# Two-layer graph network on one core: the node update moved into the turns of the last edge pass, and index loads in pieces

## The chip, the cores and the metric

One core of a Trainium2 chip runs the whole program. The metric is the device time of one execution in microseconds (us), lower is better. Engines: PE (TensorE matmul; PEld is its weight load), DVE (VectorE), ACT (ScalarE), POOL (GpSimd), and SP (SyncE), which here only issues transfers. ACT and POOL issue transfers too. PSUM has eight banks, `banks[0]` to `banks[7]`; the rest of the fast memory is SBUF.

## The reference, cut to what matters

6250 nodes with 128 features, 100000 edges sorted by `dst`, 32 attributes on each edge.

```python
def sage(x, W, b, R):                 # layer 0: twice, hidden width 16
    agg = segment_sum(x[src], dst); deg = segment_sum(1, dst)
    return (agg / max(deg, 1)) @ W + b + x @ R
x = layernorm(x + sage(relu(sage(x, W1, b1, R1)), W2, b2, R2))

h   = concat([x[src], edge_attr]) @ W1 + b1            # layer 1: [100000, 256]
h   = gelu(layernorm(h, g1, be1))
agg = segment_sum(h @ W2 + b2, dst)
u   = gelu(layernorm(concat([x, agg]) @ Wu + bu, gu, beu))
out = layernorm(x + (u + x))
```

The last two lines are the node update: they need a node's sum over all its edges, and nothing of other nodes.

## The kernel before

The nodes are 49 tiles of 128 (`NT`), the edges 98 groups of 1024 (`NG`). Five stages follow each other, each in a block that begins when the one before has ended on all engines.

**Preparation** (lines 195 to 592). SP loads the `dst` numbers (`dgi`, one row for each group), then `dst` and `src` again by columns (`dcol`, `scol`), then the weights of layer 1. ACT's queue loads the node features `x` in four parts at the same time. DVE waits for `dgi` (`s_dg`), takes maxima, waits for all columns (`s_col`), and works out for each group the first node, and for each edge its distance from that (`relg`). POOL clears `sums` and part of `table`. PE turns the results over, takes the positions of the blocks (`s_pos`), averages the weights, and then goes through the 49 tiles of `x` four at a time (`turn`, `products`). DVE splits these into a table in three bf16 parts (`split_parts`), which SP stores.

**Two edge passes of layer 0** with `hidden_stage` between them, and **`x1_stage`**, which makes the layer-1 table `tab3` (578 floats for each node) and copies the degrees into a row `degrow`. The change leaves them alone, but for where the degrees go.

**The last edge pass, `sum_pass1`.** A turn `k` of 49 takes two groups, `u` = 0 and 1; group `g = 2k + u`. All engines run the same loop:

- POOL gathers the 1024 table rows of a group with eight indirect transfers (`gather`, line 649).
- DVE, in `vector_step(k, u)`: adds the sums of group `g - 3` to the node sums (`add_sums`, line 1390), builds the one-hot columns of `g - 1` (`hot_columns`, 1396), adds the gathered rows of `g` to PE's edge products (`add_rows`, 1342; four additions, each for two of eight banks' halves), inverts deviations (`invert`), and takes variances of `g` between the scalings of `g - 1` (`variances`, `scale_rows`, 1356).
- PE, in the same step: the edge products of `g` (1252; the later ones wait for `add_rows`), the turning of the next group's attributes (`turn_edges`, 1240), and the sums of `g - 2` (`sum_group`, 1264, 32 instructions), into `banks[5]` for `u` = 0 and `banks[6]` for `u` = 1.
- ACT: copies the turned attributes to SBUF (`keep_turned`, 1295), Gelu of `g - 1` (1308), and a square root (1300). Gelu and square root each load their table.

Since `dst` is sorted, the sums of a tile are complete some turns after its edges came by. `end_round` then clears semaphores. The pass would run again if a group spanned 128 nodes or more (`turnsi`).

**`update_stage`.** All 49 tiles, in batches of four: four matmuls of a tile (degree, `x1T`, two halves of `sums`: lines 1482, 1483, 1485), after four filler matmuls for each batch (1477). Then moments on DVE (1493, 1499), a power on POOL (1561), scaling (1514), Gelu, a second normalization, the store.

Lines that the trace names: 390 `dgf` from `dgi`; 393 first use of the columns; 319 POOL clears `sums`; 401 `relg`; 875 first instruction of the first edge pass.

Of the kernel before, what the change touches and what calls it, by code (L numbers as in the profile page):

```python
# [34 lines left out]
P = 128  # L35
G = 8
# [9 lines left out]
def gnn(nc, x, src, dst, ea, A, out):  # L46
# [25 lines left out]
    KZ = HZ + H0 + 1  # L72

# [26 lines left out]
    tab2 = nc.dram_tensor("tab_h", (NP, TW), bf16, kind="Internal").ap()  # L100
    tab3 = nc.dram_tensor("tab_x1", (NP, RW), f32, kind="Internal").ap()

    ctx = ExitStack()
    with ctx:
# [99 lines left out]
        with ExitStack() as tmp:  # L204
            def ts_(name, shape, dt=f32):
# [20 lines left out]
            nones = ts_("nones", [1, P])  # L226
            W1a, W1b, W1c = ts_("W1a", [C, H1]), ts_("W1b", [P, H1]), ts_("W1c", [C, H1])
# [7 lines left out]
             s_xT, s_xTsb, s_p, s_read, s_tab, s_st, s_lof, s_posd) = (sem("p_" + a) for a in (  # L235
                 "dg col w wr wc idx id const zero pad dup sel v max gm rel cm cs lc rows relT relsb lcT lcsb bb pos cent "
                 "avg fold tr trsb prod xT xTsb p read tab st lof posd").split())
            s_x = [sem(f"p_x{u}") for u in range(len(XPART))]
            TBANK, PBANK = (1, 2), (0, 3)
            with nc.Block() as block:  # L240
                @block.sync
                def _(sp):
                    sp.dma_start(dgi[0:NG - 1, :], dst[0:(NG - 1) * GE].rearrange("(g e) -> g e", e=GE)).then_inc(s_dg, 16)
                    sp.dma_start(dgi[NG - 1:NG, :], dst[LAST:E][None, :]).then_inc(s_dg, 16)
                    for to, of in ((dcol, dst), (scol, src)):
                        sp.dma_start(to[:, 0:NBLK - 1, :], of[EA:EA + (NBLK - 1) * BR * P].rearrange(
                            "(k r e) -> r k e", k=NBLK - 1, e=P)).then_inc(s_col, 16)
                        first = EA + (NBLK - 1) * BR * P
                        sp.dma_start(to[0:LASTC, NBLK - 1, :],
                                     of[first:first + LASTC * P].rearrange("(r e) -> r e", e=P)).then_inc(s_col, 16)  # L250

                        sp.dma_start(to[LASTC:BR, NBLK - 1, :],
                                     of[E - P:E][None, :].broadcast_to((BR - LASTC, P))).then_inc(s_col, 16)
# [23 lines left out]
                def _(pool):  # L277
# [6 lines left out]
                    nc.gpsimd.iota(pidx[:], [[0, 1]], base=0, channel_multiplier=1)  # L284
                    nc.gpsimd.iota(ciota[:], [[1, B], [0, W]], base=0, channel_multiplier=0)
# [22 lines left out]

                    pool.wait_ge(s_const, 1)
                    pool.wait_ge(s_max, 1)  # L310
# [3 lines left out]
                    pool.wait_ge(s_lc, 1)  # L314
                    pool.wait_ge(s_dup, 1)
                    nc.gpsimd.tensor_copy(lof[:], loi[:]).then_inc(s_lof, 1)
                    nc.gpsimd.memset(table[:, :, ONE + 1:TW], 0.0)
                    nc.gpsimd.memset(table[:, :, ONE:ONE + 1], 1.0).then_inc(s_pad, 1)
                    nc.gpsimd.memset(sums[0:HZ, 0:2, :], 0.0)
                    for u in range(2):  # L320
                        nc.gpsimd.memset(counts[u][:, :, B * W:P], 0.0)

                @block.scalar
                def _(act):
                    act.dma_start(WR1[:, 0:H0], A["L0_W1"]).then_inc(s_wr, 16)
                    act.dma_start(WR1[:, H0:2 * H0], A["L0_R1"]).then_inc(s_wr, 16)
                    act.dma_start(b1b[:], A["L0_b1"][None, :].broadcast_to((P, H0))).then_inc(s_wr, 16)
                    act.wait_ge(s_pad, 1)
                    for b, part in enumerate(XPART):
                        if part[-1] < NT - 1:  # L330
                            act.dma_start(x1s[:, part[0]:part[-1] + 1, :],
                                          many(x, part[0], len(part))).then_inc(s_x[b], 16)
                        else:
                            act.dma_start(x1s[0:TAIL, NT - 1, :], x[N - TAIL:N, :]).then_inc(s_x[b], 16)
# [37 lines left out]
                def _(v):  # L372
# [129 lines left out]
                    for b in range(2, len(XPART)):  # L502
                        split_parts(v, b)

                @block.tensor
                def _(pe):
# [1147 lines left out]
```

## Time and profile before

| | us |
|---|---|
| median of 3 runs | 2096.69 (2087.87 to 2100.43) |
| the profiled execution, its own time | 2086.9 |
| its span, first to last instruction | 2085.1 |
| preparation, to the first instruction of the first edge pass | 97.4 |
| end of the last addition of the last edge pass | 1966.7 |
| first matmul of `update_stage` | 1970.4 |

Over the whole span PE is busy 75%, DVE 81%, ACT 59% and POOL 68%. No engine is full over the span, so each stage has to be read for itself: which wait ends last in it. A line of a timeline has the start, the busy time, engine, line and operation, and in brackets the idle time just before it and what ended that. The clock column of a stretch is the granted TensorE clock as a share of full speed: 0.50 is 1.2 GHz and 1.00 is 2.4 GHz. Sums of parts are made against the profiled execution's 2086.9, which lies 0.5% below the median.

### The profile page before, as it was taken

What the parts mean: (1) busy time and instruction counts of PE and PEld (TensorE: products, weight loads), DVE (VectorE), ACT (ScalarE), POOL (GpSimd) and SP (SyncE); (2) the same over time, 40 slices, a digit from 0 to 9 for tenths busy, and PEclk for the clock granted to TensorE, in tenths of its full rate; (3) what the DMA queues carried; (4) which work ended last, traced back from release to release, by engine and by line L of the source; (5) the groups of instructions that cost most, each with busy time, mean ns of one, the idle gap of its engine ahead of it and who ended that gap; (6) DMA issues with size and microseconds to landing.
All of it is one profiled execution on the core that took longest, in us unless ns stands there. A gap on an engine that the chain in (4) does not pass through costs nothing. (4 is left out here: it accounts for less than half of the span.)

```text
span 2085.1 us, 49867 instructions
## 1 busy us (share of the span) xinstructions
PE 1559.0 (75%) x14090; PEld 1176.3 (56%) x14090; DVE 1688.5 (81%) x6233; ACT 1235.3 (59%) x1892; POOL 1423.8 (68%) x1416
## 2 busy tenths in 40 slices
PE   0798888868888888564777777777777777777796
PEld 0565655546655565443656556656656655555574
DVE  2698999956999999556888888888888888888546
ACT  0398998946989899343555555555555545555313
POOL 2177777754777777557777777777777777777235
PEclk9899999986999999776888888888888888888868
DMA  3100001001000100134444444444444444444101
GB/s 105 17 14 13 14 14 16 14 12 23 14 15 14 16 14 14 36 111 127 130 124 131 130 125 131 129 125 128 130 126 129 126 129 130 125 131 130 43 16 47
DMA packets 121936, 157.43 MB, mean 76 GB/s; under 512 B 58985, under 2 KB 95038, under 8 KB 121760
## 3 DMA queue, kind: packets, MB, share of 16 engines
q0 software_dynamic: 53504, 124.22, 23.1%
q1 hardware_dynamic: 66132, 27.83, 5.1%
q10 hardware_dynamic: 2124, 3.22, 0.6%
q8 instruction: 88, 1.44, 0.3%
q14 instruction: 88, 0.72, 0.1%
HBM read 143.09 MB, written 12.06 MB: 74 GB/s over the span
## 5 line engine op out<-in xcount | busy, mean ns | idle before, releaser
L649 POOL DMA_INDIRECT rows<-tab_x,idx x784 | 753.7, 961 | 266.8 <-issue 237.5
L867 ACT CAST counts<-banks 128x600 bf16<-128x600 f32 x1080 | 628.1, 707 | 71.1 <-PE banks L836 68.4
L836 PE MATMUL banks<-comp_hot,lo_hot 128*128 128x300 bf16 x2160 | 459.2, 298 | 79.9 <-DVE comp_hot L876 61.5
L1252 PE MATMUL banks<-WQ,eaT 32*128 32x289 f32 x1568 | 237.6, 511 | 281.8 <-DVE s L1342 280.4
L876 DVE TENSOR_SCALAR comp_hot<-wide,comp 128x600 bf16<-128x600 f16 x1080 | 398.7, 369 | 0.3 <-issue 0.2
L649 POOL DMA_INDIRECT rows<-tab_p,idx x248 | 279.6, 1127 | 119.8 <-issue 75.3
L1342 DVE TENSOR_TENSOR s<-rows,banks 128x578 f32<-128x578 f32 x392 | 280.1, 752 | 73.5 <-DMA rows<-tab_x,idx 42.7
L1356 DVE SCALAR_TENSOR_TENSOR hid<-s,rstd,bank 128x256 f32<-128x256 f32 x784 | 337.3, 472 | 0.0
L649 POOL DMA_INDIRECT rows<-tab_h,idx x248 | 275.2, 1110 | 81.3 <-issue 75.3
L1252 PEld LDWEIGHTS banks<-WQ,eaT 32*128 32x128 f32 x1568 | 101.9, 203 | 371.4 <-DVE s L1342 357.4
L1308 ACT ACTIVATE hid<-hid 128x1024 f32<-128x1024 f32 x196 | 207.2, 1057 | 173.1 <-DVE hid L1356 173.1
L875 DVE TENSOR_SCALAR lo_hot<-iota,lo 128x128 bf16<-128x128 bf16 x1080 | 279.5, 259 | 15.3 <-issue 6.6
L795 PEld LDWEIGHTS bank<-table,counts 128*128 128x128 bf16 x5292 | 253.6, 97 | 59.1 <-ACT counts L867 2.5
L1264 PE MATMUL banks<-hot,hid 128*128 128x128 f32 x1568 | 270.1, 354 | 2.3 <-ACT hid L1308 2.3
L795 PE MATMUL bank<-table,counts 128*128 128x49 bf16 x5292 | 269.9, 184 | 2.3 <-DVE sumsb L885 2.3
L1264 PEld LDWEIGHTS banks<-hot,hid 128*128 128x128 f32 x1568 | 269.7, 272 | 2.5 <-ACT hid L1308 2.5
L836 PEld LDWEIGHTS banks<-comp_hot,lo_hot 128*128 128x128 bf16 x2160 | 130.6, 97 | 202.1 <-DVE comp_hot L876 136.5
L1295 ACT COPY eaT<-banks 128x256 f32<-128x256 f32 x98 | 36.5, 372 | 322.7 <-PE banks L1240 322.7
L1264 PE MATMUL bank<-hot,hid 128*128 128x128 f32 x1568 | 209.3, 299 | 2.4 <-ACT hid L1308 2.4
L1264 PEld LDWEIGHTS bank<-hot,hid 128*128 128x128 f32 x1568 | 205.7, 215 | 2.9 <-ACT hid L1308 2.5
L1396 DVE TENSOR_SCALAR hot<-iota,rel 128x128 f32<-128x128 bf16 x784 | 166.3, 298 | 0.0
L903 DVE TENSOR_SCALAR hot<-iota,rel 128x128 bf16<-128x128 bf16 x496 | 135.4, 276 | 0.0
(252 smaller groups left out, 1559.6 us busy)
## 6 DMA issues: line engine op xcount, KB each, us to landing
ebuf<-in_edge_attr SPq DMA_DIRECT2D x98, 128.0 KB
rows<-tab_x,idx POOLq DMA_INDIRECT x784
tab_x<-n_tab SPq DMA_DIRECT2D x12, 578.0 KB, 3.7
rows<-tab_p,idx POOLq DMA_INDIRECT x248, 2.5
rows<-tab_h,idx POOLq DMA_INDIRECT x248, 2.5
out<-n_y SPq DMA_DIRECT2D x12, 256.0 KB, 2.3
idx<-in_src SPq DMA_DIRECT2D x160, 4.0 KB
tab_p<-table SPq DMA_DIRECT2D x3, 256.0 KB, 3.2
```

The lines of the kernel that those rows point to most:

```text
L649: nc.gpsimd.indirect_dma_start(out=rows[u][:, j, :], out_offset=None, in_=table[:, :], in_offset=bass.IndirectOffsetOnAxis(ap=idx[u][:, j: ...
L795: last = nc.tensor.matmul(OUT[:, 0:TC], counts[s][:, a, :], table[:, a, 0:TC], start=a == 0, stop=a == NT - 1)
L836: last = nc.tensor.matmul(Z[slot][:, b * 512:b * 512 + HB], lo_hot[oh][:], comp_hot[oh][:, b * HB:(b + 1) * HB], start=True, stop=True)
L867: nc.scalar.copy(to.rearrange("p (b a) w -> p b a w", b=2), of.rearrange("p b (a w) -> p b a w", w=W)).then_inc(f_act, 1)
L875: nc.vector.tensor_scalar(lo_hot[slot][:], iota[:], lo[:, bass.ds(n, 1)], None, ALU.is_equal)
L876: nc.vector.tensor_scalar(comp_hot[slot][:], wide[:], comp[:, bass.ds(n, 1)], None, ALU.is_equal).then_inc(f_oh, 1)
L1252: nc.tensor.matmul(banks[QB[j % len(QB)]][:, 0:RW], eaT[u][q * EC:(q + 1) * EC, h, :], WQ[q * EC:(q + 1) * EC, :], start=True, stop=True). ...
L1264: last = nc.tensor.matmul(banks[AB[u]][:, h * WIN:(h + 1) * WIN], hid[u][:, j, h * P:(h + 1) * P], hot[u][:, j, :], start=j == 0, stop=j = ...
L1308: nc.scalar.activation(part, part, ACT.Gelu).then_inc(s_act, 1)
L1342: nc.vector.tensor_tensor(out=s[u][:, j:j + 2, :], in0=rows[u][:, j:j + 2, :], in1=pair[:, :, 0:RW], op=ALU.add).then_inc(s_s, 1)
L1356: last = nc.vector.scalar_tensor_tensor(out=hid[u][:, j, :], in0=s[u][:, j, 1:1 + H1], scalar=rstd[:, j:j + 1], in1=banks[BETA][:, 0:H1], ...
L1396: last = nc.vector.tensor_scalar(hot[u][:, j, :], iota[:], rel[:, bass.ds(g * G + j, 1)], None, ALU.is_equal)
```

## The change

Four things.

1. `update_stage` is gone. In turn `k` of the last pass, from `k = 3` on, tile `t = k - 3` is updated (46 tiles, 0 to 45), and tiles 46 to 48 follow after the pass as one batch. For each turn PE gets four matmuls (`update_products`) ahead of `sum_group` of `u` = 0, which wait for two new copies on ACT (`copy_tile`: 128x256 of `sums`, 128x128 of `x1T`); ACT gets also a square root, a Gelu and a final scaling; DVE nine small instructions, five in `u` = 0 and four in `u` = 1; SP a load of 128 degrees and a store of a tile of 64 KB.
2. `sum_group` of both `u` now writes `banks[5]` alone, and waits for the addition of the group before; `banks[6]` is the update's.
3. The pass runs again if a group needs a tile that is updated too early (`late`, added to `turnsi`).
4. In the preparation, index loads are cut into 96 + 1, 112 + 8 and 48 + 5 rows; `scol` goes first on ACT's queue; the loads of `x` go from ACT's queue to SP's, behind `dcol` and before the weights. POOL clears half of `sums` before its wait for DVE, DVE the other half. The copy `lof` goes from POOL to ACT. PE begins with the tiles of `x`, and takes positions, averages, turned weights and weight products between and behind them.

The diff, cut:

```diff
+            def load_columns(eng, to, of):
+                full = of[EA:EA + (NBLK - 1) * BR * P].rearrange("(k r e) -> r k e", k=NBLK - 1, e=P)
+                for a, b in ((0, 112), (112, BR)):
+                    eng.dma_start(to[a:b, 0:NBLK - 1, :], full[a:b]).then_inc(s_col, 16)
...
+                for a, b in ((0, 48), (48, LASTC)):
...
                 def _(sp):
-                    sp.dma_start(dgi[0:NG - 1, :], dst[0:(NG - 1) * GE].rearrange("(g e) -> g e", e=GE)).then_inc(s_dg, 16)
+                    for rows in (range(0, 96), range(96, NG - 1)):
+                        sp.dma_start(dgi[rows[0]:rows[-1] + 1, :], ...).then_inc(s_dg, 16)
                     sp.dma_start(dgi[NG - 1:NG, :], dst[LAST:E][None, :]).then_inc(s_dg, 16)
-                    for to, of in ((dcol, dst), (scol, src)):
...
+                    load_columns(sp, dcol, dst)
+                    sp.wait_ge(s_pad, 1)
+                    for b, part in enumerate(XPART):
+                            sp.dma_start(x1s[:, part[0]:part[-1] + 1, :], many(x, part[0], len(part))).then_inc(s_x[b], 16)
...
                 def _(pool):
+                    nc.gpsimd.memset(sums[0:HZ, 1, :], 0.0)
...
                     pool.wait_ge(s_max, 1)
...
-                    nc.gpsimd.tensor_copy(lof[:], loi[:]).then_inc(s_lof, 1)
-                    nc.gpsimd.memset(sums[0:HZ, 0:2, :], 0.0)
                 def _(act):
+                    load_columns(act, scol, src)
...
                 def _(v):
+                    nc.vector.memset(sums[0:HZ, 0, :], 0.0)
...
                 def _(pe):
                     for m in range(NBT):
                         turn(m)
+                        if m == 1:
+                            positions()
                         if m > 0:
                             products(m - 1)
+                        if m == 8:
+                            averages()
+                        if m == 10:
+                            turn_weights()
                     products(NBT - 1)
+                    weight_products()
```

The last pass:

```diff
                 def sum_group(pe, k, u):
-                    need(pe, s_add[u], k)
+                    need(pe, s_add[1 - u], k + u)
-                            last = nc.tensor.matmul(banks[AB[u]][:, h * WIN:(h + 1) * WIN],
+                            last = nc.tensor.matmul(banks[AB][:, h * WIN:(h + 1) * WIN],
...
+                def node_products(to, deg, x, sum_of):
+                    nc.tensor.matmul(to, deg, b2Wu[:], start=True, stop=False)
+                    nc.tensor.matmul(to, x, Wua[:], start=False, stop=False)
+                    for h in range(HH):
+                        last = nc.tensor.matmul(to, sum_of(h), W2Wu[:, h, :], start=False, stop=h == HH - 1)
+                    return last
+                def update_products(pe, t):
+                    pe.wait_ge(s_cp, t + 1)
+                    pe.wait_ge(s_deg, 16 * t + 16)
+                    need(pe, s_w1, t)
+                    node_products(nodes, degt[:], x1t[:], lambda h: sumT[:, h, :]).then_inc(s_A, 1)
+                def pe_turn(pe, k):
+                    for u in range(2):
+                        products(pe, k, u)
+                            turn_edges(pe, k + u, 1 - u)
+                        if u == 0 and not (first and k < LAGT):
+                            update_products(pe, k - LAGT)
+                            sum_group(pe, k - 1, u)
...
+                def copy_tile(act, t):
+                    act.wait_ge(s_add[1], t + 2)
+                    need(act, s_A, t)
+                    nc.scalar.copy(sumT[:], sums[:, :, bass.ds(t * P, P)])
+                    nc.scalar.copy(x1t[:], x1T[:, bass.ds(t, 1), :]...).then_inc(s_cp, 1)
+                def act_turn(act, k):
+                    for u in range(2):
+                            keep_turned(act, k + u, 1 - u)
+                        if u == 0 and begun:
+                            copy_tile(act, t)
+                        if u == 1 and older:
+                            normalized(act, t - 1)       # Identity, bias and scale from DVE
+                            gelu(act, k - 1 + u, 1 - u)
+                        if u == 1 and begun:
+                            node_gelu(act, t)
+                        deviation(act, k, u)
+                        if u == 0 and begun:
+                            node_deviation(act, t)       # square root
...
+                    def between():                       # vector_step, after two of the four additions
+                        if u == 0 and older:
+                            residual(v, t - 1)           # 2 * x1s + w, 128x128
+                        if u == 1 and begun:
+                            roots(v, t)                  # reciprocal, 128x2
+                    def later():
+                        if u == 1 and older:
+                            shift(v, t - 1)              # 128x1
+                        def piece():                     # n-th place among the variances
+                            if u == 0 and n == 0 and older: second_stats(v, t - 1)
+                            if u == 0 and n == 1 and older: second_moments(v, t - 1)
+                            if u == 0 and n == 2 and begun: first_stats(v, t)
+                            if u == 0 and n == 3 and begun: first_moments(v, t)
+                            if u == 1 and n == 0 and begun: by_gamma(v, t)
+                            if u == 1 and n == 1 and begun: plus_beta(v, t)
...
+                    @each(sp, NI - 1, LAGT + 2)          # SP
+                        for u in range(2):
+                            load(i, u, False)
+                            load_degrees(i - LAGT)       # waits for s_A of the tile before
+                            store(i - LAGT - 2)
...
-        update_stage()
```

The batch of three after the pass: PE's products of the three tiles, three `bn_stats`, four `bn_aggr`, a power on POOL, scaling, `beu` added on DVE, Gelu, residual, three `bn_stats` and three `bn_aggr`, a power, the shift, three scalings on ACT, two stores.

## Rows read from the trace of the kernel before

**Rows 1.** Stretches: busy us (count) by engine, PEclk, DMA share, GB/s
```profile
0.00:52.00 52.00, 0.81 (x4) 0.37 (x4) 14.28 (x15) 2.23 (x4) 15.12 (x27) 1.00 0.39 105
1100.00:1900.00 800.00, 586.53 (x3895) 476.31 (x3894) 697.92 (x2025) 416.22 (x467) 598.90 (x624) 0.83 0.47 128
```
**Rows 2.** Groups by line, 1100 to 1900: busy us, mean ns, idle before
```profile
L649 POOL DMA_INDIRECT rows<-tab_x,idx x624 | 600.2, 962 | 201.4 <-issue 188.6 <-DVE s L1342 6.7 <-DMA idx<-in_src 6.1
```
**Rows 3.** Waits, 1100 to 1900: us in total, times, longest us
```profile
DVE sums L1390 <- PE banks L1264: 37.8, 38, 1.6
DVE s L1342 <- DMA rows<-tab_x,idx: 22.8, 34, 2.9
```
**Rows 4.** Timeline of one turn of the last pass, from 1316.76
```profile
1316.76 0.41 DVE L1390 TENSOR_TENSOR sums<-sums,bank 128x256 f32 x1
...
1319.02 1.42 DVE L1342 TENSOR_TENSOR s<-rows,banks 128x578 f32<-128x578 f32 x2 [0.26 <-DMA rows<-tab_x,idx]
...
1319.83 2.00 PE L1252 MATMUL banks<-WQ,eaT 32*128 32x289 f32 x8 [3.25 <-DVE s L1342]
...
1322.25 5.83 PE L1264 MATMUL banks<-hot,hid 128*128 128x128 f32 x32
...
1322.49 0.37 ACT L1295 COPY eaT<-banks 128x256 f32<-128x256 f32 x1 [2.94 <-PE banks L1240]
...
1328.21 0.42 DVE L1390 TENSOR_TENSOR sums<-sums,banks 128x256 f32 x1 [1.38 <-PE banks L1264]
...
1332.56 3.74 PE L1264 MATMUL bank<-hot,hid 128*128 128x128 f32 x32
...
1337.17 0.41 DVE L1390 TENSOR_TENSOR sums<-sums,bank 128x256 f32 x1
```
**Rows 5.** Stretches of that turn, PE alone: busy us (count), PEclk, DMA share, GB/s
```profile
1326.00:1326.50 0.50, 0.50 (x4) 0.50 0.34 65
...
1327.00:1327.50 0.50, 0.50 (x7) 1.00 0.25 78
```
**Rows 6.** Timeline, end of the last pass and `update_stage`
```profile
1966.30 0.42 DVE L1390 TENSOR_TENSOR sums<-sums,bank 128x256 f32 x1 [4.78 <-PE bank L1264]
...
1970.39 1.03 PE L1477 MATMUL bank<-iota 128*128 128x512 bf16 x2 [4.22 <-PEq L624]
...
1974.50 0.79 PE L1482 MATMUL banks<-b2Wu,degrow 1*128 1x128 f32 x2
...
1976.80 0.79 PE L1482 MATMUL banks<-b2Wu,degrow 1*128 1x128 f32 x2
...
2017.24 0.48 PE L1482 MATMUL banks<-b2Wu,degrow 1*128 1x128 f32 x2
...
2018.51 0.48 PE L1482 MATMUL banks<-b2Wu,degrow 1*128 1x128 f32 x2
```
**Rows 7.** Groups by line in `update_stage`: busy us, mean ns, idle before
```profile
L1514 DVE SCALAR_TENSOR_TENSOR n_w<-banks,n_rs,gub 128x128 f32<-128x128 f32 x49 | 13.5, 337 | 3.6 <-POOL n_sh L1568 3.6
L1493 DVE BATCH_NORM_STATS2 n_sta<-banks 128x6 f32<-128x128 f32 x49 | 11.0, 285 | 46.8 <-PE banks L1485 46.8
L1499 DVE BATCH_NORM_AGGREGATE n_ag<-n_sta 128x2 f32<-128x6 f32 x49 | 4.8, 158 | 1.5 <-issue 0.2
L1561 POOL TENSOR_TENSOR n_rs<-n_ve,halfs 128x4 f32<-128x4 f32 x4 | 4.1, 1029 | 39.9 <-DVE n_ve L1545 39.9
```
**Rows 8.** Timeline, preparation
```profile
27.56 0.69 DVE L390 CAST p_dgf<-p_dgi 98x1024 f32<-98x1024 int32 x1 [25.23 <-DMA p_dgi<-in_dst]
...
40.56 0.49 DVE L393 CAST p_dcf<-p_dcol 120x640 f32<-120x640 int32 x1 [11.05 <-DMA p_scol<-in_src]
...
43.10 10.89 POOL L319 MEMSET sums<- 64x12800 f32 x1
43.22 11.33 DVE L401 TENSOR_SCALAR p_relg<-p_dgf,p_gmin 98x1024 f32<-98x1024 f32 x1
...
97.40 0.26 DVE L875 TENSOR_SCALAR lo_hot<-iota,lo 128x128 bf16<-128x128 bf16 x1 [3.14 <-PEq L240]
```
**Rows 9.** A stretch of the preparation: busy by engine, PEclk, DMA share, GB/s
```profile
16.00:18.00 2.00, 0.00 (x0) 0.00 (x0) 0.00 (x0) 0.00 (x0) 0.00 (x0) 1.00 0.07 26
```

More of the change, by code:

```diff
@@ L564, in products, with positions @@
                         last.then_inc(s_p, 1)
-                    pe.wait_ge(s_posd, 1)
+                    def positions():
+                        pe.wait_ge(s_cs, 1)
+                        pe.wait_ge(s_bb, 1)
+                        for k in range(NBLK):
+                            to = banks[0][0:B * W, POS.start + k * LB:POS.start + (k + 1) * LB]
+                            nc.tensor.matmul(to, which[:, :, :].rearrange("r c w -> r (c w)"), starts[:, k, :], start=True,
+                                             stop=False)
+                            last = nc.tensor.matmul(to, nones[:, 0:B * W], bb[:, k * LB:(k + 1) * LB], start=False, stop=True)
+                        last.then_inc(s_pos, 1)
@@ L1371, in variances @@
                     scale(range(0, 2))
+                    pieces[0]()
                     v.wait_ge(s_c, 3 * g + 1)
@@ L1374, in variances @@
                     scale(range(2, 4))
+                    pieces[1]()
                     v.wait_ge(s_c, 3 * g + 2)
@@ L1400, in vector_step, with by_gamma, plus_beta @@
+                def by_gamma(v, t):
+                    v.wait_ge(s_rs, t + 1)
+                    nc.vector.scalar_tensor_tensor(out=w[:], in0=nodes, scalar=rs[:, 0:1], in1=gub[:],
+                                                   op0=ALU.mult, op1=ALU.mult).then_inc(s_w1, 1)
+                def plus_beta(v, t):
+                    v.wait_ge(s_w1, t + 1)
+                    nc.vector.tensor_tensor(out=w[:], in0=w[:], in1=banks[CONST][:, BEU], op=ALU.add).then_inc(s_w, 1)
                 def vector_step(v, k, u):
-                    start = isinstance(k, int) and k < 2
@@ L1404, in vector_step @@
-                    has = lambda n: not start or 2 * k + u >= n
+                    first = isinstance(k, int)
+                    has = lambda n: not first or 2 * k + u >= n
+                    t = k - LAGT
+                    begun, older = not first or t >= 0, not first or t >= 1
                     if has(3):
@@ new lines, in _ @@
+                    v.wait_ge(s_y, left + 1)
+                    nc.vector.scalar_tensor_tensor(out=u23[:], in0=x1s[:, LASTS[0]:LASTS[0] + n, :], scalar=2.0, in1=w3[:],
+                                                   op0=ALU.mult, op1=ALU.add).then_inc(e_v, 1)
+                    v.wait_ge(e_v, 3)
+                    for k in range(n):
+                        last = nc.vector.bn_stats(st4[:, k, :], u23[:, k, :])
+                    last.then_inc(e_v, 1)
+                    v.wait_ge(e_v, 4)
```

542 lines of the change are left out of this document (280 added, 262 removed).

## The prediction

> **What bounds the kernel now.** First the page's slices, then each stage by its own view. In the last pass no engine is full: of 800 us DVE is busy 698, PE 587, POOL 599 [rows 1]. The groups by line show why POOL sets the pace all the same: its 624 gathers take 600.2 us, and the 201.4 us between them are 0.32 us before each one, with next to nothing that waits for another engine [rows 2]. Sixteen gathers of a turn are 16 x 1.284 = 20.5 us, and a turn takes 800/39 = 20.5. The reader is to see that a gap after each instruction of a chain is part of that chain.
>
> The waits of DVE show how near the second bound is. In 39 turns it waits 22.8 us for gathered rows, 0.58 a turn, and 37.8 us for PE's sums, 0.97 a turn [rows 3]. The first is the slack of a second loop, from DVE to PE to DVE. One turn shows it [rows 4]: the half with `u` = 0 begins at 1316.76; the first addition starts at 1319.02 (0.26 of that waits for rows, so 2.0 without); PE resumes 0.81 later at 1319.83, has the attributes turned when ACT's copy starts at 1322.49, and runs the sums until 1328.08; DVE, idle for 1.38, goes on at 1328.21. The half with `u` = 1 takes 8.96, to 1337.17, and there PE ends its sums at 1336.30, before DVE needs them. So what is put on PE between 1319.83 and 1328.08, or on DVE in `u` = 1, lengthens the turn once 0.58 us is used up; what DVE does in `u` = 0 after its first addition, up to 1.4 us, is free.
>
> PE's clock belongs to this. The sums of `u` = 0 take 5.83, those of `u` = 1 3.74, with 32 instructions each [rows 4]. At 1326.0 the granted clock is 0.50 (1.2 GHz), with four instructions in half a microsecond, at 1327.0 it is 1.00 with seven [rows 5]; before it fell PE had stood idle for about 2.8 of the 3.25 us that it waited for DVE [rows 4].
>
> The other two stages: from the end of the last addition at 1966.72 to the span's end at 2085.1 are 118.4 us, of which the update's matmuls begin at 1970.39 [rows 6]. The preparation ends at 97.40; DVE waits 25.2 us for `dgi`, 11.05 more for the columns, and then stands 11.33 us in `relg` while POOL clears `sums` for 10.89 [rows 8].
>
> **The change, part by part.**
>
> *Preparation.* Columns are in use at 40.56 [rows 8]. Index loads are 1.0 MB; at the mean rate of the first 52 us, 105 GB/s [rows 1], they take 9.5 us, and with some 2 us to start and land they are there at 12 rather than 40.6, now that `x` queues behind them: 28 us. The wait in `relg` goes, since POOL's half of the clearing (5.4 us) falls into the time in which DVE waits for `dgi`: some 10 us. Work that moves: half of the clearing on DVE, 5 us by POOL's rate, lies beside PE's positions and first tiles; weights now come behind `x`, and I take 2 us for that; weight products are now behind the last tile on PE, 2 us, but beside the store of the table. PE's other order (the tiles no longer wait for positions and averages) may give up to 10; I count 5. 28 + 10 - 2 + 5 = 41, bounds 22 and 46. The low one: the stall goes, and only the 11.05 us of waiting for columns with it.
>
> Why `dgi` comes so late is in [rows 9]: from 16 to 18 us the DMA share is 0.07, a sixteenth, at 26 GB/s, though 388 KB were asked for at 0.8 us. The Trainium skill, "DMA: Bandwidth & Descriptors", section "Why a DMA increments its semaphore by 16 and not by 1", says that a transfer runs on the largest number of engines up to 16 that divides its row count: 97 rows run on one, 96 on all 16. The row agrees. By that page alone 96 rows would land in about 3 us and the gain be some 4 us more, 45 (an estimate from the page).
>
> *`update_stage` and the tail.* Off the path go the 114.7 us from 1970.39 to the end [rows 6]. On it comes the batch of three, after the last addition: PE 3 x 1.28 = 3.8 (tiles at the high clock: 2018.51 - 2017.24 [rows 6]); on DVE six statistics and seven aggregates of at most 0.285 and 0.158 [rows 7], 2.8, and three scalings of 0.34, with four more small ones 2.5; two powers of 1.03 on POOL [rows 7]; ACT some 2; ten handovers of 0.1; store and end 4 (estimates from the same stage). That is 18.2. 23 more semaphores to clear add about 1.2. Net -95, give or take 4.
>
> *The turns*, 46 of them with an update. In `u` = 0 PE now waits after the turned attributes until ACT has copied them and then a tile: ACT starts at 1322.49, and its copy of 128x256 takes 0.37 [rows 4]. The two new copies are of 128x256 and 128x128 and are not in the trace; by that row they are at most 0.37 each, and overlapped not under 0.3 together. With two handovers PE stands 1.0 us (0.7 to 1.2). Then four matmuls: 2.30 a tile at the low clock, 1.28 at the high one [rows 6]. The clock is low there today, so 2.1. The sums follow: at least 3.74, at most the 5.83 of today [rows 4]. I take 4.2: the update's matmuls now fill part of the stretch at the low clock. Counted from the start of the half: 2.0 + 0.81 + 2.62 + 1.0 + 2.1 + 4.2 + 0.13 = 12.9, less some overlap 12.7. DVE's new work in this half (residual, two statistics, two aggregates, about 1.0 [rows 7]) lies inside that.
>
> In `u` = 1 DVE gets `by_gamma` (0.25 to 0.34 [rows 7]), `plus_beta` of the same size, and two of under 0.2: 0.8, so 8.96 + 0.8 = 9.75. A turn is then 12.7 + 9.75 = 22.45, that is 1.95 more than 20.5, and 46 x 1.95 = +90. Bounds: with both new pieces at the high clock 11.5 + 9.75 = 21.3 (+37); with 2.3 and 5.83 14.7 + 9.75 = 24.4 (+180).
>
> *At nothing.* One sum bank for two: the addition that `sum_group` now waits for is the first thing DVE does in the half, 5.5 us before the sums start (1316.76 against 1322.25 [rows 4]); if DVE came later, PE's sums and all that queues behind them would wait for it. ACT's new square root and Gelu stand beside their like, so no table is loaded more often, and ACT idles 2.94 us [rows 4] each half. SP: two issues and a wait for `s_A` of the tile before, which is a turn old; behind it queue the next index and attribute loads. POOL: nothing in the turns. The store of 64 KB and 512 B of degrees are small beside 128 GB/s x 20.5 us = 2.6 MB [rows 1].
>
> *Sum:* 2086.9 - 41 - 95 + 90 = 2041. The median of the runs is 0.47% above the profiled execution, so 2050 is the forecast beside 2096.7.
>
> **Rivals.** *POOL stays the bound.* If PE does not drop to the low clock, the halves are 10.5 and 9.75 and POOL's 20.5 hides the update: 2086.9 - 136 = 1951, scaled 1960. Against it: PE's idle time before `u` = 0, after which it already runs low, grows by the 0.8 us of `u` = 1. For it: the update's matmuls fill a part of the turn.
>
> *The update costs the turn more than the old stage did.* PE, in `u` = 0, at the low clock through update and sums: 24.4 a turn, +180, 2131, scaled 2141: slower. It decides from +136/46 = 3.0 us a turn on (slower by over 1% from 3.4). For it: longer idle time, and a new wait in the middle of PE's work. The Trainium skill, "TensorE: Matmul & The Clock Gate", section "HAM oscillation — how this bites in real kernels", speaks for it: waits between short bursts of matmuls bring the clock down again each time. Against it: today the clock rises within the sums in this half.
>
> *The loads gain little.* With `x` and weights in one queue PE's `averages` wait for weights: preparation gains 15, 2067, scaled 2077: within 1%. Against it: SP was held up by `dgi` on few engines, which goes.
>
> *The pass runs twice* if `late` is set: +1000. In the reference's inputs the nearest group keeps 125 nodes' distance; under 1%.
>
> **How the numbers follow.** Forecast (a turn of 21.6 to 23.2) 0.50, POOL the bound or nearly 0.15, a turn of 23.2 to 24.0 or poor loads 0.22, a turn over 24.0 0.12, twice 0.01. The range takes the first three but for the ends: 1985 to 2110; the likeliest alone 2010 to 2080. About 1% is what a measurement tells from no change: faster by that 0.68, within it 0.19, slower 0.13.
>
> **What would show it.** In the profile after: a turn, from one line of `add_sums` to the next but one, of 22 to 23; DVE's wait for the sums of `u` = 0 near 2.5 and that for rows gone; POOL waiting for `add_rows`; a gap of 1 us on PE between the turned attributes and the update. The first edge pass begins near 56, and 22 to 24 us lie behind the last addition of the turns. The forecast is wrong if PE's sums of `u` = 0 take 3.7 or over 6, or if `dgi` still lands after 15 us.

## The result, and the profile after

The changed kernel takes 2120.4 us (median of 16 runs) where the kernel before takes 2099.6 (16 runs beside them): a ratio of 1.0093, with a 95% interval of 1.0066 to 1.012. It is slower by 0.9%; 2050 was forecast. Its profiled execution took 2127.9 us, with a span of 2125.7.

The stages of the two profiled executions, from the starts of the instructions that separate them:

| stage, us | before | after | difference | forecast |
|---|---|---|---|---|
| preparation, to the first edge pass | 97.4 | 66.9 | -30.5 | -41 |
| from there to the first row addition of the last pass | 853.0 | 862.5 | +9.5 | 0 |
| last pass, to the end of its last addition | 1016.3 | 1169.9 | +153.6 | +90 |
| from there to the end of the span | 118.4 | 26.4 | -92.0 | -95 |

The differences add up to +40.6, as the spans do. Both ends came near the forecast; the turns did not. The stretch 1100 to 1900 of the changed kernel, first busy us (count) by engine in the order PE, PEld, DVE, ACT, POOL, with PEclk, DMA share and GB/s:

```profile
1100.00:1900.00 800.00, 574.16 (x3620) 459.53 (x3622) 641.93 (x2049) 401.50 (x569) 513.05 (x535) 0.79 0.43 113
```

Its waits in that stretch (us in total, times, longest us), and in the last fence a line of the kernel before that [rows 3] lacks, the wait for the other bank of its sums:

```profile
DVE sums L1545 <- PE banks L1344: 137.1, 33, 4.2
...
POOL rows L695 <- DVE s L1493: 125.9, 34, 4.1
...
PE bank L1351 <- ACT n_x1t L1420: 38.5, 33, 1.2
```

```profile
DVE sums L1390 <- PE bank L1264: 13.1, 17, 1.2
```

Against [rows 1, 3] every engine is less busy: VectorE's wait for sums, in the kernel before 37.8 for one bank and 13.1 for the other, went from 50.9 to 137.1 us, its wait for gathered rows is no longer among the waits, and POOL, which set the pace [rows 2], now waits 125.9 us for VectorE. So the bound moved from the gathers to the loop from VectorE to PE and back. One turn shows where, in the timeline of the changed kernel:

```profile
1513.91 0.41 DVE L1545 TENSOR_TENSOR sums<-sums,banks 128x256 f32 x1
...
1515.81 1.41 DVE L1493 TENSOR_TENSOR s<-rows,banks 128x578 f32<-128x578 f32 x2
...
1516.61 2.00 PE L1332 MATMUL banks<-WQ,eaT 32*128 32x289 f32 x8 [3.40 <-DVE s L1493]
...
1519.26 0.37 ACT L1400 COPY eaT<-banks 128x256 f32<-128x256 f32 x1 [2.37 <-PE banks L1320]
1519.53 0.41 ACT L1419 COPY n_sumT<-sums 128x256 f32 x1
...
1519.84 0.30 ACT L1420 COPY n_x1t<-x1T 128x128 f32 x1
...
1520.43 0.76 PE L1351 MATMUL bank<-b2Wu,n_degt 1*128 1x128 f32 x2 [1.21 <-ACT n_x1t L1420]
...
1522.56 5.65 PE L1344 MATMUL banks<-hot,hid 128*128 128x128 f32 x32
...
1528.35 0.42 DVE L1545 TENSOR_TENSOR sums<-sums,banks 128x256 f32 x1 [4.16 <-PE banks L1344]
```

The half with `u` = 0 takes 14.4 us (1513.91 to 1528.35), the other half 9.5, a turn 23.9, in every turn counted below within 0.12 us. PE alone in half microseconds of that turn (busy us and count, PEclk, DMA share, GB/s), and in the second fence of the turn of the kernel before in [rows 4, 5]:

```profile
1516.00:1516.50 0.50, 0.00 (x0) 0.82 0.67 198
1516.50:1517.00 0.50, 0.39 (x2) 0.50 0.57 134
1526.00:1526.50 0.50, 0.50 (x4) 0.50 0.60 213
1526.50:1527.00 0.50, 0.50 (x6) 0.94 0.01 0
```

```profile
1319.50:1320.00 0.50, 0.17 (x2) 0.81 0.04 9
...
1326.50:1327.00 0.50, 0.50 (x6) 0.86 0.64 176
```

The granted clock falls to 0.50 (1.2 GHz) 0.3 us before PE resumes after 3.40 us without work and rises again near 1526.5, 9.9 us after it resumed. In that turn of the kernel before this was 6.8 us (1319.83 to about 1326.6 [rows 4]). Edge products, transposes, update and most of the sums run at half speed.

The turn of [rows 4] is one of several kinds. In the kernel before the stretch at the low clock falls now into one half of a turn and now into the other: over the middle 39 turns the sums of `u` = 0 took 3.74 to 6.20 us, 5.48 in the mean, and those of `u` = 1 3.74 to 5.53, 4.40 in the mean. The line below is one of `u` = 1 (timeline of the kernel before). In the changed kernel they take 5.64 to 5.74 and 3.74 in every turn.

```profile
1394.81 5.37 PE L1264 MATMUL bank<-hot,hid 128*128 128x128 f32 x32
```

### The profile page after: what moved, and what is told of

Read it like the earlier page. It is cut to its first block and busy times, and to the rows that moved or that the text cites. A ratio compares the mean times of both kernels' runs of the same rounds, so it can differ in the third digit from the quotient of the medians.

```text
span 2125.7 us, 50793 instructions
## 1 busy us (share of the span) xinstructions
PE 1581.7 (74%) x14038; PEld 1198.7 (56%) x14038; DVE 1692.1 (80%) x6391; ACT 1266.9 (60%) x2062; POOL 1383.1 (65%) x1375
## 5 line engine op out<-in xcount | busy, mean ns | idle before, releaser
L1344 PE MATMUL banks<-hot,hid 128*128 128x128 f32 x3136 | 464.2, 319 | 3.7 <-ACT hid L1413 3.7
L1344 PEld LDWEIGHTS banks<-hot,hid 128*128 128x128 f32 x3136 | 460.4, 237 | 4.5 <-ACT hid L1413 4.1
L1332 PE MATMUL banks<-WQ,eaT 32*128 32x289 f32 x1568 | 244.2, 535 | 283.4 <-DVE s L1493 282.0
L695 POOL DMA_INDIRECT rows<-tab_h,idx x248 | 283.7, 1144 | 80.8 <-issue 75.3
L1332 PEld LDWEIGHTS banks<-WQ,eaT 32*128 32x128 f32 x1568 | 109.4, 215 | 368.1 <-DVE s L1493 354.1
L1545 DVE TENSOR_TENSOR sums<-sums,banks 128x256 f32 x98 | 40.8, 417 | 199.4 <-PE banks L1344 199.4
```

The costliest lines, as they stand in the source:

```text
L695: nc.gpsimd.indirect_dma_start(out=rows[u][:, j, :], out_offset=None, in_=table[:, :], in_offset=bass.IndirectOffsetOnAxis(ap=idx[u][:, j: ...
L1332: nc.tensor.matmul(banks[QB[j % len(QB)]][:, 0:RW], eaT[u][q * EC:(q + 1) * EC, h, :], WQ[q * EC:(q + 1) * EC, :], start=True, stop=True). ...
L1344: last = nc.tensor.matmul(banks[AB][:, h * WIN:(h + 1) * WIN], hid[u][:, j, h * P:(h + 1) * P], hot[u][:, j, :], start=j == 0, stop=j == G ...
```

## Experiments

Turns are given as the mean over 44 turns, from the starts of `add_sums` (the sixth to the fifth from last, of 98); a turn takes 20.56 us in the kernel before and 23.90 in the changed kernel. Ratios are to runs of the kernel before on the same chip, with 95% intervals.

**The two halves of the change apart.** The new preparation in front of the old pass and update stage; and the old preparation in front of the new pass.

> The kernel before with the new preparation alone (loads in pieces, its order of work, the clearing on other engines); last edge pass and update stage as before. If the preparation's gain is what the profile of the changed kernel shows at its end (97.40 to 66.93 us), the first edge pass starts near 67 us and the time falls by 25 to 31 us, a ratio of 0.985 to 0.988. Rival: the gain is partly given back later, since the changed kernel's two edge passes and the node stage behind them took 9.5 us more; then the fall is 15 to 21 us, and the stretch from the first edge pass to the first row addition of the last pass is again near 862 us in place of 853.

> The kernel before with the new last edge pass and its update in the turns; preparation as before. If the two halves of the change only add up, it is slower than before by some 55 to 62 us (153.6 more in the pass, 92 less behind it): 2150 to 2160 us, a ratio near 1.027. Rival: the length of a turn hangs on something the new preparation set (where memory lies, when the pass begins against the clock); then the turn is not 23.9 us and the ratio is well off 1.027.

The preparation alone: 2057.3 us, ratio 0.9806 (0.9752 to 0.9859), turn 20.58. The pass alone: 2164.8 us, ratio 1.0294 (1.0225 to 1.0364), turn 23.90. The product of the two ratios is 1.0094: the halves add up, and all the loss is in the turns. By the medians the preparation gains 40 us (2057.3 against 2097.3; the interval is 30 to 52), more than the 30.5 of the profiled executions. A reason is in the profile of the second kernel. First the start of its first edge pass (timeline), then ten microseconds of the same code in it and, in the last fence, in the kernel before (columns as above):

```profile
113.66 0.26 DVE L884 TENSOR_SCALAR lo_hot<-iota,lo 128x128 bf16<-128x128 bf16 x1 [3.17 <-PEq L242]
```

```profile
80.00:90.00 10.00, 10.00 (x51) 10.00 (x51) 3.25 (x8) 2.33 (x4) 0.00 (x0) 0.50 0.13 20
```

```profile
80.00:90.00 10.00, 10.00 (x95) 10.00 (x93) 5.72 (x17) 3.97 (x7) 0.00 (x0) 1.00 0.21 32
```

The same old preparation ended at 97.4 us [rows 8] with the clock at 1.00, and at 113.7 with 0.50. In the three further runs below that keep it, it ended at 113.2 (e8), 112.4 (e10) and 112.2 (e12). The profiled execution of before was the quick case. Nor are the 9.5 us in the middle shown to be an effect of the change: the stretch took 852.4 us in e1, 853.4 in e3, 857.6 in e4 and 859.6 in e2, and 859.2, 848.8 and 849.7 in e8, e10 and e12, where its code is the old one.

**The hole closed.** ScalarE copies the tile before the turned attributes:

```
 act_turn, u == 0:
+    copy_tile(act, t)
     keep_turned(act, k + u, 1 - u)
-    copy_tile(act, t)
```

> The changed kernel with one reordering on ACT: in u=0 the two copies for the update go ahead of the copy of the turned edges, so that PE finds them ready and the hole of 1.2 us ahead of the update's products closes. Theory (work in line): what stands between PE's resumption and the sums sets the turn, so it shrinks by 1.0 to 1.2 us, 46 to 55 us in all, to about 2070. Rival (clock): the sums only start sooner at the low clock, which rises 9.9 us after PE resumes in any case; then sums of u=0 grow from 5.7 to 6.5 us or more and the turn shrinks by 0.6 us or less, under 28 us in all.

2040.5 us, ratio 0.973 (0.9675 to 0.9785), turn 22.14: 1.76 less than 23.90, outside both expectations. That is more than the hole of 1.21, and the rival's premise is wrong: the clock does not rise 9.9 us after PE resumes in any case. In the first turn below (timeline; then PE alone, as above) PE has stood idle for 3.40 us, as in the changed kernel, and the clock rises near 1497.8, 6.9 us after PE resumed, close to the kernel before; the sums take 4.78. In the next turn they take 6.01. These two kinds alternate, and the mean is 5.35, against 5.67 in the changed kernel.

```profile
1490.92 2.00 PE L1332 MATMUL banks<-WQ,eaT 32*128 32x289 f32 x8 [3.40 <-DVE s L1493]
...
1494.78 1.06 PE L1354 MATMUL bank<-W2Wu,n_sumT 128*128 128x128 f32 x4
...
1495.63 4.78 PE L1344 MATMUL banks<-hot,hid 128*128 128x128 f32 x32
...
1516.94 6.01 PE L1344 MATMUL banks<-hot,hid 128*128 128x128 f32 x32
```

```profile
1497.50:1498.00 0.50, 0.50 (x5) 0.69 0.76 166
```

**The update in PE's idle time, first try.** Four turns behind instead of three, and the products between the fourth and the fifth edge product, where PE waits for VectorE:

```
-LAGT = 3
+LAGT = 4
 products, u == 0:  for j in range(G):
+    if j == G // 2: update_products(pe, k - LAGT)
```

> The changed kernel with the update four turns behind (the last four tiles as a batch), its two copies ahead of the copy of the turned edges on ACT, and its four products on PE between the fourth and the fifth of u=0's edge products, where PE idles 3.4 us for VectorE. Theory (work in line): nothing of the update is left between PE's resumption and the sums, so the turn falls from 23.9 to 20.5 us or below and the time to 1950 to 1980. Rival (the update's share on VectorE and ScalarE sets the turn, 16 small instructions): the turn stays above 22 us and the time above 2030. Rival (clock): products in the gap raise the clock earlier in the turn, the sums of u=0 take under 4.5 us and the turn falls below 20 us, with a time under 1950.

2054.5 us, ratio 0.9794 (0.9739 to 0.9849), turn 22.35. The number lies where the first rival put it, but not for the rival's reason. Waits of this kernel, 1100 to 1900:

```profile
DVE s L1496 <- PE banks L1334: 87.1, 61, 3.3
...
PE bank L1353 <- ACT n_x1t L1423: 84.4, 33, 3.1
```

The copies stand on ScalarE behind a Gelu, a table load of 1.28 us and a square root; PE, in order, holds the fifth edge product until they come, and VectorE waits for that product instead of for the sums. The wait was moved, not removed; that it is the copies' place on ScalarE and not the new work there or on VectorE is what the next run shows.

**The update in PE's idle time, with its data ready.** The copies are made a turn earlier, and the degrees are loaded ahead of the second half's loads:

```
-if u == 0 and begun: copy_tile(act, t)
+if u == 1 and not last turn: copy_tile(act, t + 1)
 load(i, 0, False)
+load_degrees(i - LAGT)
 load(i, 1, False)
-load_degrees(i - LAGT)
```

> As e4_gap_lag4, with the two copies on ScalarE made in u=1 of the turn before and the degrees loaded earlier, so that nothing but PE's own order holds the update's products: they start as soon as the fourth edge product of u=0 is done. In e4 they started 2.9 us later, behind two table loads of ScalarE, and pushed the fifth product by 2 us. Theory (work in line): the update then lies whole in PE's idle time and the turn falls from 22.35 to 20.5 us or a little under, the time to 1945 to 1975. Rival (VectorE's new instructions set the turn once PE does not): it stays above 21.5 us, the time above 2000.

1965.7 us, ratio 0.9407 (0.9354 to 0.9461), turn 20.54: as expected of work in line. The update starts as the fourth product is done and ends before VectorE lets PE go on. The stretch 1100 to 1900, then the timeline of one turn:

```profile
1100.00:1900.00 800.00, 627.41 (x4206) 521.04 (x4206) 746.01 (x2374) 466.11 (x662) 598.89 (x624) 0.83 0.48 132
```

```profile
1510.34 0.42 DVE L1548 TENSOR_TENSOR sums<-sums,banks 128x256 f32 x1 [0.28 <-PE banks L1346]
...
1510.73 0.38 PE L1353 MATMUL bank<-b2Wu,n_degt 1*128 1x128 f32 x2
...
1513.05 1.42 PE L1334 MATMUL banks<-WQ,eaT 32*128 32x289 f32 x8 [1.08 <-DVE s L1496]
```

POOL is at 598.89 us with 624 gathers, the numbers of [rows 1]: the gathers set the turn again, and VectorE carries the update's work (746 us against 698) inside it.

**The clock alone.** The changed kernel in its own order, with products that nobody reads in PE's idle time:

```
 products, u == 0:  for j in range(G):
+    if j == G // 2:
+        need(pe, s_w1, k - LAGT)
+        for _ in range(10): matmul(banks[NODE][:, C:4 * C], iota, iota x3)
```

> The changed kernel with ten products of 384 columns that nobody reads, on PE between the fourth and the fifth of u=0's edge products, where it idles some 3.4 us; the order of the rest is unchanged. Theory (clock): most of the 3.4 us that a turn grew by is the low clock, under which edge products (2.00 us), update (2.1 us) and most of the sums (5.7 us) run; if the fillers keep the high clock, these take about 1.4, 1.1 and 3.8 us and the turn falls to 20 to 21.5 us, the time by 110 to 170 us. Rival (order alone, the hole and the chain of copies on ScalarE, or VectorE's new instructions, set the turn): the turn stays above 23 us, within 40 us of the changed kernel, or the time gets longer where the fillers delay the fifth product.

1978.1 us, ratio 0.9473 (0.9406 to 0.9541), turn 20.72, as the first expectation has it. Nothing was taken out and the hole is still there; the timeline of one turn, and PE alone in two microseconds of it (1503 and 1507):

```profile
1501.21 1.80 PE L1332 MATMUL bank<-iota 128*128 128x384 bf16 x10
...
1506.38 0.45 PE L1356 MATMUL bank<-b2Wu,n_degt 1*128 1x128 f32 x2 [1.15 <-ACT n_x1t L1425]
...
1507.53 3.74 PE L1349 MATMUL banks<-hot,hid 128*128 128x128 f32 x32
```

```profile
1503.00:1504.00 1.00, 0.58 (x5) 1.00 0.62 156
...
1507.00:1508.00 1.00, 1.00 (x11) 1.00 0.32 111
```

With the clock at 1.00 edge products take 1.42, the update starts its sums 1.15 us after it began (2.13 before), the sums take 3.74, 3.88 in the mean of the turns. 3.2 of the 3.34 us that a turn had grown are given back by the clock alone, down to what the gathers take.

**The update's products alone.** In the kernel before, with one bank for the sums; first the bank by itself, then the products.

```
-AB = (5, 6)
+AB = (5, 5)
 sum_group:
-    need(pe, s_add[u], k)
+    need(pe, s_add[1 - u], k + u)
```

> The kernel before with one bank for the sums of both halves of a turn, as the changed kernel has it; nothing else. If the second bank was not needed, the turn stays at 20.5 us and the ratio is 1.000 within its interval. Rival (part of the longer turn is the lost bank, since sums of one half must wait until VectorE has added the other's): the turn grows by 0.5 to 2 us, the time by 25 to 90 us.

2098.4 us, ratio 1.0024 (0.9987 to 1.0061), turn 20.59. The second bank was not needed.

```
 turn_edges(pe, k + u, 1 - u)
+if u == 0: four products of the update's shapes into bank 6
 sum_group(pe, k - 1, u)
```

> As e8_one_bank, with the update's four products alone put into each turn of the last edge pass, where the changed kernel has them (behind u=0's edge products and transposes, ahead of its sums), from data that is ready, into a bank that nobody reads; the update stage stays, so the work is extra. It measures what PE's part of the update costs by itself, with no copies, no hole and nothing new on VectorE and ScalarE. Theory (work on PE at the low clock sets the turn): 22.0 to 22.3 us a turn as in e3, where the hole was closed; the time 70 to 85 us over before. Rival (VectorE's and ScalarE's 16 new instructions carry part of it): the turn stays under 21.3 us, the time less than 40 us over before.

2148.6 us, ratio 1.0249 (1.0178 to 1.0319), turn 21.65: between the two expectations. PE's products by themselves cost 1.06 us a turn. The sums behind them took 5.09 us in the mean; the timeline of three turns:

```profile
1483.83 5.68 PE L1264 MATMUL banks<-hot,hid 128*128 128x128 f32 x32
...
1506.02 4.86 PE L1264 MATMUL banks<-hot,hid 128*128 128x128 f32 x32
...
1527.43 4.42 PE L1264 MATMUL banks<-hot,hid 128*128 128x128 f32 x32
```

The hole with the slower work behind it costs the 1.76 us between e3 and the changed kernel. The 0.49 us from 21.65 to the 22.14 of e3 would be the copies and the new work on VectorE and ScalarE; that is a difference of two kernels, and no run shows it by itself.

**Was POOL the bound before?** The fillers in the old pass, nothing of the update in it:

```
 products, u == 0:  for j in range(G):
+    if j == G // 2:
+        for _ in range(10): matmul(banks[6][:, 0:3 * P], iota, iota x3)
```

> As e8_one_bank (the kernel before with one bank for its sums), with the fillers of e5 in u=0 of every turn and nothing of the update. Theory (POOL's 16 gathers of 1.284 us set the old turn, the sums at the low clock are hidden under them): the sums of u=0 fall from 5.8 to 3.8 us and the turn stays at 20.4 to 20.6 us, the time within 1% of before. Rival (the loop over PE and VectorE sets the old turn): it falls by 1 to 2 us and the time by 45 to 95 us.

2099.5 us, ratio 0.999 (0.9947 to 1.0034), turn 20.66. PE's sums of `u` = 0 took 3.94 in the mean, in place of 5.48, and nothing came of it. The low clock fell into the other half instead (5.19 in place of 4.40), so this run alone does not free PE's loop of it. That the gathers set the turn is shown by their own line (1100 to 1900): of the 200.1 us between them only 8.8 wait for a load and 7.9 for VectorE, and 16 x (601.2 + 200.1) / 620 are 20.68 us, the turn.

```profile
L649 POOL DMA_INDIRECT rows<-tab_x,idx x620 | 601.2, 970 | 200.1 <-issue 183.3 <-DMA idx<-in_src 8.8 <-DVE s L1346 7.9
```

**The preparation's clock.** In the changed kernel PE ran the node tiles at 1.2 GHz, 2.45 us a group of four, where [rows 8]'s execution had 1.28. Three tries: the narrow products for positions behind the transposes of the sixth group (on e1); behind the last group (on e6, with half of the semaphores at the end cleared by ScalarE); and that with fillers. In all three PE waits for `s_bb` ahead of the first products, as the positions had done.

```
 for m in range(NBT): turn(m)
-    if m == 1: positions()
+    if m == 5: positions()       # e7; e9: behind the loop
     if m > 0: products(m - 1)
+    if m == 1: pe.wait_ge(s_bb, 1), in e11 behind ten products of 256 columns, bf16
+    if 0 < m < 10: two products of 256 columns, bf16   # e11 alone
```

> As e1_prep_only, with the narrow products for the positions (10 products of 12 columns, 2.9 us) moved from the second to the sixth of PE's groups of node tiles. In e1 and in the changed kernel PE ran from 28 to 64 us at 1.2 GHz, and a group of four tiles took 2.45 us; in the profile of the kernel before, the same groups took 1.28 us at 2.4 GHz. Theory (the clock falls in those narrow products and the following work never raises it): with wide work from the start the clock stays high, a group takes 1.28 us and the first edge pass starts 10 to 14 us sooner, near 55 us. Rival (it falls anyhow): the first edge pass starts at 66 to 69 us as in e1.

> As e6_gap_ready, with two more edits. In the preparation the narrow products for the positions go behind the last group of node tiles (in e7, where they stood after the fifth group, the clock was high for 25 to 33 us, a group took 1.28 us, and it fell in those products). Theory (they bring the clock down): it stays high to the end of the groups, each takes 1.28 us and the first edge pass starts at 50 to 54 us. Rival (it falls after some 10 us of the groups themselves): 58 to 61 us as in e7. And the clearing of 47 semaphores at the end of the pass is shared between VectorE and ScalarE: if it is what fills most of the 9.5 us from the last store's bytes to VectorE's last instructions, 3 to 4 us go; if it is something else, under 1 us. The pass itself is as in e6, 20.5 us a turn. Time 1945 to 1960.

> As e9_best, with products that nobody reads in the preparation: ten of 256 columns (bf16) where PE idles 2 us ahead of the first group's products, and two more behind each of the first nine groups. In e9 PE was busy without a pause from 30 to 50 us, in transposes and products of 32 columns, and the granted clock stayed 0.50; the first edge pass started at 62.4 us. Theory (wide products keep the clock up where the groups alone do not): the groups stay at 1.28 us plus 0.2 for the new products, and the first edge pass starts at 50 to 55 us, the time is 8 to 12 us under e9's. Rival (the clock falls at 28 to 33 us whatever PE does there): groups of 2.45 us plus 0.4, a start at 64 to 67 us.

The first edge pass began at 61.05, 62.41 and 62.37 us, the times were 2047.4, 1962.3 and 1966.6, the ratios 0.9778, 0.9362 and 0.9364 (0.9719 to 0.9837, 0.9304 to 0.942, and 0.9318 to 0.941). The starts of e7 and e11 lie between their two expectations, and that of e9 just behind its rival's; the times of e9 and e11 do not differ from that of e6 beyond their intervals, nor that of e7 from e1's. Of the clearing at the end (45 semaphores, not 47) half was moved off VectorE: its idle time ahead of its last two instructions fell from 13.09 us in e6 to 11.18, between the two expectations. A stretch of e9, two of e11 (columns as above), and the timeline of e11 where its clock falls:

```profile
30.00:35.00 5.00, 5.00 (x26) 5.00 (x27) 5.00 (x6) 1.17 (x2) 0.00 (x0) 0.50 0.01 3
```

```profile
30.00:35.00 5.00, 5.00 (x50) 4.95 (x50) 5.00 (x6) 2.16 (x4) 0.00 (x0) 1.00 0.02 3
...
40.00:45.00 5.00, 4.74 (x25) 4.63 (x25) 3.60 (x14) 0.77 (x2) 0.00 (x0) 0.61 0.25 38
```

```profile
40.26 0.70 PE L599 MATMUL banks<-p_W1c,p_avg 128*128 128x256 f32 x2 [2.11 <-DVE p_buc L497]
```

In e9 the clock fell near 28.5 us, in the groups themselves, so it falls without the positions too. In e11 the groups kept 1.00 with the fillers, 1.47 us each; then PE reached the averages sooner than VectorE had centred the weights, stood 2.11 us, and the clock fell behind that. The gain turned into a new wait, and the preparation ended as in e9.

## Why the prediction was wrong

- *What bounds the kernel*: right. The gathers' own lines show it ([rows 2], and in e12), and the turn grew as soon as PE's four products were put into it (e10). But two readings behind it are of a single turn or a single line. The sums of 5.83 and 3.74 [rows 4] are 5.48 and 4.40 in the mean, and the wait for sums is 50.9 us with the line of the other bank, not 37.8. The 2.8 us without work before the clock fell are in no row: it fell near 1319.8, 3.2 us after PE had stopped.
- *Preparation, -41*: by the medians -40 (e1), by the profiled executions -30.5. The loads and the stall did what was expected: `dgi` was there at 6.17, the columns were in use at 13.12 (12 forecast), and `relg` was done at 17.48, where it had been at 54.55 [rows 8], 37.1 us of the 38 in the sum. The Trainium skill, "DMA: Bandwidth & Descriptors", section "Why a DMA increments its semaphore by 16 and not by 1", had said that 96 rows run on all 16 engines; the trace agrees, as far as they and the two short loads beside them were there at 6.17 and the 97 rows of before at 27.56 [rows 8]. Some 5 us of the stall moved: VectorE's cast of `dgi` took 5.78 us, where it had taken 0.69 [rows 8], while POOL cleared. The timeline of the changed kernel:

```profile
5.07 5.42 POOL L334 MEMSET sums<- 64x6400 f32 x1
6.17 5.78 DVE L407 CAST p_dgf<-p_dgi 98x1024 f32<-98x1024 int32 x1 [3.84 <-DMA p_dgi<-in_dst]
...
13.12 0.48 DVE L410 CAST p_dcf<-p_dcol 120x640 f32<-120x640 int32 x1
...
16.74 0.74 DVE L418 TENSOR_SCALAR p_relg<-p_dgf,p_gmin 98x1024 f32<-98x1024 f32 x1
...
66.93 0.25 DVE L921 TENSOR_SCALAR lo_hot<-iota,lo 128x128 bf16<-128x128 bf16 x1 [1.74 <-PEq L260]
```

   What failed lies behind `relg`: there the sum takes 3 us off (2 for the weights, 5 for PE's order), and the time to the first edge pass grew by 6.6, from 42.9 to 49.5, with the node tiles at the low clock. I missed that the old preparation has two speeds, by PE's clock, and that the profiled execution to which I added was the quick one; scaling by 0.47% hid it. In e8, with the old preparation at the low clock, the same part takes 59.1. So that the medians agree with -41 is partly luck: the sum went from 97.4 to 56, at the high clock, and by the profiled executions the step was from about 113 to 67, at the low one.
- *Stage and tail, -95*: -92, inside its 4. PE's three tiles took 1.28 us each as forecast. Behind the last store, issued at 2112.41, VectorE's last instructions started only at 2124.52, and the span ended 13.3 us behind it; I had put 4 us for store and end and 1.2 for the semaphores, for which the prediction has no row, and the sum still held 3.7 from the last addition to 1970.39, which the changed kernel does not wait there: PE's products start right behind the addition. Clearing half of the semaphores elsewhere gave 1.9 us back (e9).
- *The turns, +90*: this step failed, +153.6. By its own terms: hole 1.0, measured 1.21; update 2.1, measured 2.13; the half with `u` = 1 9.75, measured 9.5; sums 4.2, measured 5.65. The failed sentence is "I take 4.2: the update's matmuls now fill part of the stretch at the low clock". It counts the stretch at the low clock as a fixed time from PE's resumption, so that an update put ahead of the sums takes the low clock from them. Without a hole something of the kind came in every other turn: in e3's turn above the clock rose 6.9 us after PE resumed, and the sums took 4.78. With the hole of 1.21 it rose 9.9 us after, and the sums stayed at 5.65 in every turn. 1.45 us x 46 turns = 67 us, where the turns missed by 63.6 and the forecast by 70. With `u` = 1 there was luck: that half had taken 9.49 in the mean, not 8.96, so that 10.3 would have been its sum; it came out at 9.5 because its sums, 4.40 in the mean before, now take 3.74 in every turn. My upper end, 24.4 with sums of 5.83, was the right row; its turn was 0.5 too long.
- *The rivals*: the second one, the update costs the turn more than the old stage did, is what happened by its mechanism, the low clock through update and sums, and above its deciding point (3.34 against 3.0 us a turn). Its chance of 0.12 was for a turn over 24.0. A turn of 23.9 stood among those of 23.2 to 24.0, with 0.22, and at their upper end, which the range leaves out: by the same sum it is 2107, scaled 2117. The rule cited for it, from the Trainium skill's "TensorE: Matmul & The Clock Gate", section "HAM oscillation — how this bites in real kernels", agrees with the trace as far as the clock falls in the wait of 3.40 us in each turn; that a hole of 1.21 behind the fall keeps the clock down longer is shown by this case alone. The first rival, POOL stays the bound, 1960, is what e6 measured (1965.7) once the update lay in the idle time, at an unchanged clock of 0.83; with the clock kept up, as that rival had it, e5 measured 1978.1. The loads did not gain little (e1). The free bank was rightly put at nothing (e8), and so were ScalarE's tables and SP by the turn of e6, which has all of the new work in it and takes 20.54.
- *What would show it*: rows wait gone, POOL waiting, a hole near 1 us: right. Turn of 22 to 23, a wait for sums of 2.5 (4.16), a first edge pass near 56 (66.9), 22 to 24 us at the end (26.4): wrong. Neither of the two signs of a wrong forecast came, sums of 3.7 or over 6 and `dgi` after 15 us: sums of 5.65 pass between them, though 1.45 us in each turn decides the sign.

What stays open: why the clock's rise came 3 us later with a hole of 1.2; what brings the clock down at 28 to 33 us in the preparation; and most of the 12 us between the last store's issue and VectorE's last instructions. The versions that beat both kernels by most are e6, and e9 and e11 with the same time within their intervals: 6% under the kernel before.

## What to carry to other kernels

Before putting work on an engine, ask where in its turn it idles and put the work there, with its inputs made a turn earlier: the same update cost 3.3 us a turn behind the edge products and nothing in the idle time ahead of the fifth of them. When a stage runs at PE's low clock, read in many turns, not in one, how long after PE resumed it rises, and take the sums at the low clock's price unless a row shows otherwise; here a new wait of 1.21 us inside PE's work made that stretch 3 us longer. And look at the clock in each stage of more than one execution before a stage's time becomes a term.

## Not expected of the hardware

- PE can be busy without a pause and stay at 1.2 GHz: in e9 from 30 to 50 us, at 5.00 us of each 5.00 and a clock of 0.50, mostly with transposes and products of 32 columns. The same code ran at 1.00 in the kernel before (95 products in 10 us against 51, above). With two products of 256 columns more for each group, and ten ahead of the first, it stayed at 1.00 to 40 us (e11).
- Ten products that nobody reads, 1.80 us of PE's idle time, made a turn 3.2 us shorter (e5).
- A cast on VectorE took 5.78 us in place of 0.69 while POOL cleared memory, in the changed kernel as in e1 (5.46). In the kernel before, where it took 0.69, POOL had been idle for most of 25 us.
